# Score products of an attention block issued in 32-column quarters

**Trace summary.** One profiled execution on the slowest core, in us unless ns is written; L12 is line 12 of the kernel. 1 busy time (PEld: TensorE's weight loads), 2 busy tenths in 40 slices (PEclk: granted clock), 3 DMA queues, 4 the chain that ended last, 5 costly groups with the idle time before them and its releaser, 6 DMA issues.

```text
span 792.8 us, 21921 instructions
## 1 busy us (share of the span) xinstructions
PE 778.0 (98%) x8349; PEld 306.9 (39%) x8349; DVE 695.9 (88%) x1613; ACT 688.1 (87%) x1001; POOL 310.5 (39%) x608
## 2 busy tenths in 40 slices
PE   8999999999999999999999999999999999999997
PEld 7644434333323423334233544443333232332332
DVE  6899899999999999999948999999989999999741
ACT  2258998879999898899799998889988989999996
POOL 5365455532254250556355546733505120101213
PEclk9899999999999999999999999999999999999999
DMA  6220012110001001210121011100120000000001
GB/s 199 68 69 3 2 28 69 29 49 22 1 2 28 3 2 28 68 28 3 27 68 29 2 42 56 29 2 29 28 64 7 1 6 24 2 1 1 2 2 55
DMA packets 41064, 23.45 MB, mean 30 GB/s; under 512 B 24944, under 2 KB 40960, under 8 KB 40960
## 3 DMA queue, kind: packets, MB, share of 16 engines
q1 hardware_dynamic: 39872, 20.99, 10.1%
q10 hardware_dynamic: 1088, 1.07, 0.4%
HBM read 10.24 MB, written 6.29 MB: 21 GB/s over the span
## 4 chain that ended last, share of the span: by engine, by line
PE 89%; ACT 5%; DVE 3%; issue 2%; DMA 0%; POOL 0%; POOLq 0%; SPq 0%; ACTq 0%; DVEq 0%
PE ps L1842 32%; PE ps L1806 19%; PE ps L1830 17%; PE ps L1669 10%; ACT probs L1275 4%; PE ps L1801 3%; PE ps L1816 2%; PE ps L1735 1%; PE ps L1730 1%; ACT relu L1259 1%; PE ps L1603 1%; DVE mxp L1511 1%; PE ps L1699 1%; PE ps L1714 0%; PE ps L1725 0%
## 5 line engine op out<-in xcount | busy, mean ns | idle before, releaser
L1275 ACT ACTIVATE probs<-ps 128x1024 f32<-128x1024 f32 (+3 forms) x652 | 538.0, 894 | 44.5 <-PE ps L1830 39.6
L1842 PE MATMUL ps<-probs,v_l 128*32 128x512 f32 (+3 forms) x2560 | 293.7, 540 | 0.2
L1511 DVE TENSOR_REDUCE mxp<-ps 128x1 f32<-128x512 f32 x384 | 240.9, 683 | 10.1 <-PE ps L1806 6.1
L1830 PE MATMUL ps<-q_t,k_tl 50*128 50x512 f16 (+3 forms) x1280 | 224.5, 350 | 3.8 <-ACT probs L1275 1.4
L1806 PE MATMUL ps<-k_tl,q_t 48*128 48x128 f16 (+2 forms) x1792 | 226.9, 272 | 0.8 <-ACT probs L1275 0.5
L968 POOL TENSOR_SCALAR_AFFINE_SELECT probs<-probs 128x256 f32<-128x256 f32 (+1 forms) x192 | 92.1, 490 | 176.1 <-ACT probs L1275 175.5
L1806 PEld LDWEIGHTS ps<-k_tl,q_t 48*128 48x128 f16 x1792 | 104.2, 94 | 114.5 <-DVE mxp L1511 37.1
L1507 DVE CUSTOM_DVE_ANT_0 ps<-ps,relu 128x256 f32<-128x256 f32 (+1 forms) x256 | 135.6, 586 | 6.2 <-PE ps L1806 5.0
L1517 DVE TENSOR_REDUCE mxp<-ps 128x4 f32<-128x512 f32 x192 | 121.2, 684 | 14.4 <-PE ps L1806 13.7
L1830 PEld LDWEIGHTS ps<-q_t,k_tl 50*128 50x128 f16 x1280 | 64.8, 93 | 170.7 <-ACT probs L1275 89.4
L1259 ACT ACTIVATE relu<-ps 128x512 f32<-128x512 f32 x192 | 106.9, 609 | 9.0 <-PE ps L1806 8.4
(11 more groups left out here) (194 smaller groups left out, 629.6 us busy)
## 6 DMA issues: line engine op xcount, KB each, us to landing
q_t<-q_scratch SPq DMA_DIRECT2D x96, 64.0 KB, 2.2
q_scratch<-q_part SPq DMA_DIRECT2D x16, 256.0 KB, 2.2
out_dram<-x_sb SPq DMA_DIRECT2D x4, 512.0 KB, 3.0
x_sb<-in_L_attn_x_dram SPq DMA_DIRECT2D x3, 512.0 KB, 4.9
q_t<-m_row SPq DMA_DIRECT2D x64, 4.0 KB
wqkv_n<-in_L_ffn_W_qkv_dram ACTq DMA_DIRECT2D x1, 768.0 KB, 5.2
w_in_sb<-in_L_attn_W_in_dram SPq DMA_DIRECT2D x1, 384.0 KB, 5.2
x_sb<-in_L_attn_x_dram ACTq DMA_DIRECT2D x1, 256.0 KB, 3.2
```

The lines of the kernel that those rows point to most:

```text
L1275: last = a_.activation(out[:, done:done + banks], scores, ACT.Exp, scale=SCALE / LIFT ** 2)
L1511: last = v_.tensor_reduce(mxp[:, par, hh // 2, i, slot:slot + 1], bank_of(e)[:, :], axis=AX, op=ALU.max)
L1830: last = mm(ps[:, BANK[e][n % 2], col:col + w], k_cols(ROWS_XM, hh, l, kt, P), q_rows(ROWS_XM, c, g, hh, P * i, QW - P * i), start=True, s ...
L1842: last = mm(out_bank[VW * hh:VW * hh + VW, P * i:QW], v_l[:, l, kt, :], probs[:, s % NB, hh, P * i:QW], start=j == 0, stop=j == key_tiles( ...
```

**Old kernel.**

| | before |
|---|---|
| time, median of 3 runs | 794.84 us (794.11 to 801.94) |
| the profiled execution: time, span | 794.5 us, 792.8 us |
| TensorE products, busy | 778.0 us (98%), 8,349 instructions |
| TensorE weight loads, busy | 306.9 us (39%), 8,349 instructions |
| VectorE, ScalarE, GpSimd busy | 695.9, 688.1, 310.5 us |
| granted TensorE clock, mean | 0.992 |
| instructions in all | 21,921 |

**Task.**

```python
def _L0_ffn_ref(x, W_gate, W_qkv):
    gating = softmax(x @ W_gate.T);  idx = argmax(gating)
    q, k, v = split(x @ W_qkv.T, 3)                      # H = 16 heads, hd = 16
    k_shared = einsum('bth,bthd->btd', one_hot(idx), k)  # the chosen head's key
    v_shared = einsum('bth,bthd->btd', one_hot(idx) * max(gating), v)
    att = einsum('bhqd,bkd->bhqk', q, k_shared) / sqrt(hd)
    att = softmax(where(causal, att, -inf))
    return einsum('bhqk,bkd->bhqd', att, v_shared)
x = x + 0.5 * ffn(layernorm(x));  x = x + recurrence(layernorm(x));  x = x + 0.5 * ffn(layernorm(x))
```

**Patch.** Every score product and every product of the diagonal mask goes through `quarters`, which issues four products in its place, each with 32 columns of the stationary operand and the whole moving operand. Order, banks and semaphores stay.

```diff
                     for n in range(2):
-                        mm(blocks[:, :, n * HALF:(n + 1) * HALF], over_q[half, n, :],
-                           low[half, :].unsqueeze(1).to_broadcast([HALF, TC, HALF]), start=n == 0, stop=False)
+                        quarters(blocks[:, :, n * HALF:(n + 1) * HALF], over_q[half, n, :],
+                                 low[half, :].unsqueeze(1).to_broadcast([HALF, TC, HALF]), n == 0, False)
...
-                    last = mm(bank[:, col:col + w], q_rows(ROWS_X, c, g, hh, i * P, P), keys, start=not masked,
-                              stop=not masked or i == TC - 1)
+                    last = quarters(bank[:, col:col + w], q_rows(ROWS_X, c, g, hh, i * P, P), keys, not masked,
+                                    not masked or i == TC - 1)
...
-                        last = mm(ps[:, BANK[e][n % 2], col:col + w], k_cols(ROWS_XM, hh, l, kt, P),
-                                  q_rows(ROWS_XM, c, g, hh, P * i, QW - P * i), start=True, stop=True)
+                        last = quarters(ps[:, BANK[e][n % 2], col:col + w], k_cols(ROWS_XM, hh, l, kt, P),
+                                        q_rows(ROWS_XM, c, g, hh, P * i, QW - P * i), True, True)
```

**Forecast.** The prediction took TensorE to bound the kernel, with streaming unchanged and issue added: 795 us before, plus 18 us for later last quarters at turns to value products, plus 7 us for products of 128 columns, gave 820 us, range 780 to 885.

**Outcome.** New time over old: 1.042, so slower.

| | before | after |
|---|---|---|
| time, median of 3 runs | 794.84 us | 826.75 us (826.38 to 838.24) |
| the profiled execution: time, span | 794.5, 792.8 us | 838.2, 836.5 us |
| TensorE products, busy | 778.0 us, 8,349 | 807.1 us, 19,101 |
| TensorE idle by "issue", products | under 0.2 us | 11.7 us in 15 gaps |
| granted clock, mean | 0.992 | 0.978 |

The ratio of the times is 1.042, with an interval of 1.030 to 1.055: slower by 32 us. The profiled execution is 12 us longer than the two others, and its clock says why: in 34 us ahead of its last work the granted clock is at its lower level, 1.2 GHz, against 10 us in the profile before. The 24 us more at half speed are worth 12 us, by estimate. Of the two others, the one of 826.38 us had a mean clock of 0.993, as good as before, and the one of 826.75 us one of 0.987, so that the 32 us stand without the clock.

What follows compares the result with a forecast made beforehand.

Steps and rivals of the forecast that it cites:

- TensorE bounds the kernel: Whole kernel: TensorE busy 97.95 to 99.74 us of 100 in the stretches shown, so changes to its sequence reach the end almost whole.
- The number of products: Score and mask products: 3,456 become 13,824, with as many weight loads.
- 12 ns between two issues: TensorE's issue: estimated distance between two issues, from concurrency counts rising by four product pairs in about 50 ns.
- 75 ns at each turn from scores to values, 18 us: Before value products: last quarter starts some 75 ns later, some 400 turns, 30 us if none hidden, 18 counted.
- 7 us for bursts of short products, by their issue: Products of 128 columns: a pair of banks with eight needs 384 ns against about 270, 64 pairs, 7 us.
- The way to the faster side: Turns to 128 by 32 products: start once own 32 columns are done, 24 us back, 771 us; faster by over 1% 0.2.
- The slow rival, 25 ns between issues and over 880 us: TensorE's issue: 25 ns apart makes 200 ns of stagger per two heads, past 880 us; no chance of its own given.

**Why the prediction came out right, and for which wrong reason.**

The kernel was forecast at 820 us, slower, within 780 to 885 us; it took 826.75 us against 794.84. The side and the size are right, and the size is luck: neither of the two terms that were added to the 795 us measured what it was put at, and the main cause, waits for code, is in neither.

**TensorE bounds the kernel: right.** Its products were busy in over 97 us of each 100 us from 50 to 750 us before the change, and what it lost came out at the end: no other engine took it up.

**The number of products: nearly right.** The forecast counted 3,456 products to be cut in four and left out 128 that read the rounded half of the keys. There are 3,584, and the 10,752 added products are those of the two pages (19,101 less 8,349).

**12 ns between two issues: wrong.** It was read from counts in windows of 10 ns, as four pairs in some 50 ns. At that place of the trace before (405.02 us) eight weight loads start in 48 ns, and four products in 20: 6 to 7 ns. In the kernel after, the count of products in flight rises from 4 to 12 within 40 ns as a score step starts. These rows are windows of 20 ns; the second figure and its count are TensorE's products:

```profile
66.40:66.42 0.02, 0.02 (x4) 0.00 (x1) 0.02 (x1) 0.00 (x0) 0.02 (x1) 1.00 0.00 0
66.42:66.44 0.02, 0.02 (x10) 0.02 (x7) 0.02 (x1) 0.00 (x0) 0.02 (x1) 1.00 0.00 0
66.44:66.46 0.02, 0.02 (x12) 0.02 (x12) 0.02 (x1) 0.00 (x0) 0.02 (x1) 1.00 0.00 0
```

That is under 5 ns for a pair, and over half of all products of this trace start 2 to 5 ns after the one before.

**75 ns at each turn from scores to values, 18 us: the step that failed.** The forecast had the last of four quarters start 75 ns late before each of some 400 value products, 30 us, of which it counted 18 without saying why. It stood on the 12 ns. The count was high too: 337 times a product on a tile of 128 by 32 follows one on a score tile, in either profile. A turn after two heads of 512 columns takes 0.34 us where it took 0.32, and the median distance between value steps grew by 0.018 us, 6 us in all. The kernel in which the wide products alone were quartered shows nearly the same, 0.016 us, wherever its tile forms stay as they were; the one in which the short ones alone were, 0.000 us.

**7 us for bursts of short products, by their issue: the right place, the wrong mechanism and too small.** The main cause of the slowdown is that TensorE waits for its own instructions. The change makes 151 code packets of 16 KB out of 67. Each holds 256 instructions, 128 pairs. In dense bursts of short products TensorE runs them out before the next packet has come, and stands still in the midst of a group that waits for nothing: after seven of eight products at 75 us, after six of eight for 2.2 us at 486 us. Of TensorE's gaps of over 0.55 us, 15 end both 2.0 to 2.7 us after the start of a code packet and at the same place of a block of 256 instructions, 17.4 us in all; before, none does. By place in the block, the distances from one start to the next come to 21.6 us at that border, where the median place has 3.1 us, so that the waits for code themselves are some 18.5 us of the profiled execution.

The experiment that shows it is a pair of kernels with the same wide products in quarters. With only the first strip of each short product issued the kernel took 800.33 us. With the three other strips issued too, at two columns each, so that the instructions are those of the change and nearly all the streaming of these three strips is gone, it took 833.84 us, and the border had 18.9 us against 3.8. The 33.5 us between them are the price of having the instructions, the lower clock that came with the waits included (some 10 us, by estimate from mean granted clocks of 0.990 to 0.996 and 0.975 to 0.983), and the whole change cost 32.

On this the Trainium skill, "Runtime: NRT & Kernel Launch", section "Instruction fetch mechanics", says that code is refilled in blocks of 16 KiB, 256 instructions, while the current one runs, and that the cost of crossing a boundary is "mostly hidden". The packets agree, 2.47 MB in 151 for 38,863 instructions of TensorE; the hiding holds in the kernel before (3.3 us at the border, 3.0 at the median place) and fails in the bursts after, by the gaps above, and there the measurement decides.

**The way to the faster side** was that finer tiles would let a value product start once its own 32 columns are done, 60 ns back at each turn. The runs show none of it. The turn takes 0.34 us after and 0.32 before, and even a change from a tile of 64 by 128 to one of 64 by 32 has its price: the new form starts only as the old one has drained. The kernels that quartered only the wide, or only the short, score products came to 828.89 and 836.17 us, each as slow as or slower than the whole change, with 298 more changes of form at 0.11 to 0.12 us, 33 us. This agrees with the Trainium skill, "TensorEngine Tiling (Array Packing)", "Key Properties": changing the tiling mode, and not just the tile, drains TensorE.

**The slow rival, 25 ns between issues and over 880 us**, is out: pairs start under 5 ns apart, and the time is 826.75 us. Of the 32 us, 6 us are the small growth of all steps; it comes with the quartered wide products, and what makes its 0.018 us, the later last quarter or something else, was not tried. The rest is some 26 us. Some 18.5 us of it are the waits for code, as the profiled execution has them at the border of the blocks; the other 7 us or so were not traced to a cause. In the execution of 838.24 us the granted clock was at its lower level for 24 us more than before, 10 of them behind the hole of 2.2 us (0.58 of full speed from 490 to 500 us), and that cost, by estimate, 12 us more.

**What to carry to other kernels.**

Instructions have a supply of their own. On an engine that is the bottleneck, ask of a change that multiplies short instructions how many of them the densest stretch uses up in the time that one more block of code takes to come: here 256 instructions of TensorE in 3.3 us, the closest that two packets came, were too many, and in the kernels without such waits the packets never came closer than 4.1 us. Each of the instructions alone was nearly free. And when a change is tested in parts, see that the parts don't mix tile forms: the parts here cost 35 and 42 us and the whole 32, because each part added 298 drains that the whole never had.

**What the hardware showed that was not expected.**

- Pairs of weight load and product on different 64 by 32 tiles start under 5 ns apart; the cost of four times the products is not in their issue.
- From the start of a code packet to the instruction that waited for it 2.2 to 2.9 us pass, in the 28 gaps of over 0.55 us at the border of two blocks (15 after, 11 with two columns in three strips of each short product, 2 with the short products alone in quarters). Packets never came closer than 3.3 us in the kernel after, nor in the one whose short products stream two columns in three of their four strips.
- A change between tiles of 64 by 128 and 64 by 32 costs 0.11 to 0.12 us. That is near what the turn from 64 by 128 to 128 by 32 shows beyond its streaming: 0.32 us, less the 0.22 us from one set of four projections of 512 columns side by side to the next.
- The longest wait for code, 2.2 us, lies behind a burst of 1,445 small data packets. That these delayed the code packet was not tried.
